# The edge softmax of a graph attention layer, moved one block ahead in three engines' orders

## The diff under test

In the third layer each step of the edge softmax is written one block (or a part of one) earlier in the orders of VectorE, TensorE and ACT. The forward sum of the softmax now belongs to the batch before the loop's, so the first batch's preparation also does `add_own` and `sum_forward` for the second. On TensorE the turn of the softmax and the turn back stand before a block's `add_up`, both turns of the one-hot matrices stand together in block 0, and both groups of `spread_er` in block 1. VectorE makes the one-hot rows in block 5 and no longer in block 4. The operations, their sizes and the buffers stay as they are.

```diff
--- before.py
+++ after.py
@@ -1539,40 +1539,43 @@
                             weigh(a, b)
                         weigh_own(a, 0)
                         average(a, 0)
+                    else:
+                        soft.add_own(dve, a)
+                        soft.sum_forward(dve, a)
 
             def batch(a, after):
                 for b in range(BATCH):
                     if b == 0 and after >= 1:
-                        soft.add_own(dve, a.plus(1))
+                        soft.sum_back(dve, a.plus(1))
                     if b == 2 and after >= 1:
                         soft.invert(dve, a.plus(1))
                     if b == 3 and after >= 2:
-                        add_logits(a.plus(2))
+                        leak_logits(a.plus(2))
+                    if b == 4 and after >= 2:
+                        soft.scan_forward(dve, a.plus(2))
                     if b == 5 and after >= 2:
-                        soft.scan_forward(dve, a.plus(2))
+                        soft.lower(dve, a.plus(2))
                     if b == 6 and after >= 2:
-                        soft.lower(dve, a.plus(2))
+                        soft.add_own(dve, a.plus(2))
                     ahead(weigh, a, b, 4, after)
-                    if b == 0 and after >= 1:
-                        soft.sum_forward(dve, a.plus(1))
                     if b == 2 and after >= 1:
                         soft.weights(dve, a.plus(1))
                     if b == 3 and after >= 2:
-                        leak_logits(a.plus(2))
-                    if b == 5 and after >= 2:
+                        soft.mask_own(dve, a.plus(2), soft.trio[:, a.q, 1, :], logits, a.i + 3)
+                    if b == 4 and after >= 2:
                         soft.scan_back(dve, a.plus(2))
+                    if b == 6 and after >= 2:
+                        soft.sum_forward(dve, a.plus(2))
                     if b == 1 and after >= RG:
                         make_place(a.plus(RG))
-                    if b == 0 and after >= 1:
-                        soft.sum_back(dve, a.plus(1))
                     if b == 2 and after >= 1:
                         soft.own_less_one(dve, a.plus(1), rows[:, a.plus(1).s, :, 0, F:ROW])
                     if b == 3 and after >= 2:
-                        soft.mask_own(dve, a.plus(2), soft.trio[:, a.q, 1, :], logits, a.i + 3)
+                        soft.take_larger(dve, a.plus(2), logits, a.i + 3)
                     ahead(weigh_own, a, b, 1, after)
-                    if b == 3 and after >= 2:
-                        soft.take_larger(dve, a.plus(2), logits, a.i + 3)
-                    if b == 4 and after >= 3:
+                    if b == 2 and after >= 2:
+                        add_logits(a.plus(2))
+                    if b == 5 and after >= 3:
                         hot.make(dve, a.plus(3))
                     ahead(average, a, b, 1, after)
 
@@ -1620,18 +1623,17 @@
 
             def batch(a, after):
                 for b in range(BATCH):
-                    ahead(add_up, a, b, 3, after)
+                    if b == 1 and after >= 1:
+                        soft.turn_back(pe, a.plus(1))
                     if b == 4 and after >= 2:
                         soft.turn(pe, a.plus(2))
+                    ahead(add_up, a, b, 3, after)
                     if b == 0 and after >= 2:
                         hot.turn(pe, a.plus(2), 0)
+                        hot.turn(pe, a.plus(2), 1)
                     if b == 1 and after >= 2:
                         spread_er(a.plus(2), 0)
-                        hot.turn(pe, a.plus(2), 1)
-                    if b == 2 and after >= 2:
                         spread_er(a.plus(2), 1)
-                    if b == 1 and after >= 1:
-                        soft.turn_back(pe, a.plus(1))
 
             over_batches(pe, first, batch)
 
@@ -1657,11 +1659,10 @@
                 for b in range(BATCH):
                     if b == 0 and after >= 2:
                         hot.copy(act, a.plus(2), 0)
+                        hot.copy(act, a.plus(2), 1)
                     if b == 1 and after >= 2:
-                        hot.copy(act, a.plus(2), 1)
-                    if b == 2 and after >= 2:
                         copy_own(a.plus(2))
-                    if b == 6 and after >= 2:
+                    if b == 5 and after >= 2:
                         soft.exponentiate(act, a.plus(2))
 
             over_batches(act, first, batch)
```

## The program it belongs to

```python
h = (x @ W).reshape(N_NODES, HEADS, HEAD_DIM)
el = jnp.einsum('nhd,hd->nh', h, al)
er = jnp.einsum('nhd,hd->nh', h, ar)
e = jax.nn.leaky_relu(el[src] + er[dst], negative_slope=NEG_SLOPE_ATTN)
m = jax.ops.segment_max(e, dst, num_segments=N_NODES)
ex = jnp.exp(e - m[dst])
s = jax.ops.segment_sum(ex, dst, num_segments=N_NODES)
a = ex / s[dst]
msg = h[src] * a[:, :, None]
out = jax.ops.segment_sum(msg, dst, num_segments=N_NODES)
out = out + b.reshape(1, HEADS, HEAD_DIM)
```

## Baseline

| | before |
|---|---|
| median of 3 runs | 5252.12 us (5248.73 to 5253.5) |
| profiled execution | 5240.44 us, span 5238.8 us |
| TensorE (PE) busy, whole span | 4876.1 us (93%) |
| VectorE (DVE) busy, whole span | 4676.3 us (89%) |
| ACT, GpSimd (POOL) busy, whole span | 2112.3 us, 2105.4 us (40% each) |
| third layer, first to last start of its sums | 2387.1 to 3147.1 us |
| 2800 to 3000 us (inside the third layer) | PE 179.93, DVE 176.84, ACT 24.38, POOL 112.38 us busy; granted clock 0.98 |

### Its profile

One profiled execution on the slowest core, in us unless ns is written; L12 is line 12 of the kernel. 1 busy time (PEld: TensorE's weight loads), 2 busy tenths in 40 slices (PEclk: granted clock), 3 DMA queues, 4 the chain that ended last, 5 costly groups with the idle time before them and its releaser, 6 DMA issues. The chain is left out here.

```text
span 5238.8 us, 107088 instructions
## 1 busy us (share of the span) xinstructions
PE 4876.1 (93%) x23802; PEld 3584.3 (68%) x23802; DVE 4676.3 (89%) x14090; ACT 2112.3 (40%) x7228; POOL 2105.4 (40%) x1778
## 2 busy tenths in 40 slices
PE   4999799999989999997899897999999988999998
PEld 3777577777767777775666664555555556888887
DVE  7998699999979999997888886888888878999998
ACT  2565355555545555551111112333333323444443
POOL 0001344444444444426555541122112116777774
PEclk9999899999989999998999998999999998999999
DMA  4666454545445545437777775767677758999997
GB/s 134 204 219 209 132 159 155 161 155 159 147 130 163 157 155 163 154 124 225 239 239 241 239 215 188 230 226 233 223 236 231 228 204 226 248 242 246 241 246 158
DMA packets 928150, 1032.31 MB, mean 197 GB/s; under 512 B 78344, under 2 KB 845184, under 8 KB 928008
## 3 DMA queue, kind: packets, MB, share of 16 engines
q1 hardware_dynamic: 787448, 846.49, 49.9%
q0 software_dynamic: 140560, 184.23, 15.5%
HBM read 691.90 MB, written 469.55 MB: 222 GB/s over the span
## 5 line engine op out<-in xcount | busy, mean ns | idle before, releaser
L1092 POOL DMA_INDIRECT kept_rows<-table,gat_place x784 | 813.7, 1038 | 932.8 <-DVE gat_mean L1174 631.0
L1929 PE MATMUL qkv_product<-w_qkv,qkv_hidden_t 128*128 128x256 f32 (+1 forms) x3136 | 1079.8, 487 | 19.3 <-DVE qkv_rows L1819 18.3
L1289 PE MATMUL gat_p_next<-kept_w_gat,gat_mean_t 128*128 128x280 f32 x3136 | 880.9, 403 | 0.0
L1929 PEld LDWEIGHTS qkv_product<-w_qkv,qkv_hidden_t 128*128 128x128 f32 x3136 | 566.4, 191 | 254.3 <-issue 190.9
L1289 PEld LDWEIGHTS gat_p_next<-kept_w_gat,gat_mean_t 128*128 128x128 f32 x3136 | 577.5, 190 | 151.4 <-DVE gat_mean_t L1181 41.1
L1768 POOL TENSOR_TENSOR kept_rows<-qkv_xin,b_o_row 128x1792 f32<-128x1792 f32 x56 | 224.3, 4006 | 937.1 <-DMA out<-kept_rows 873.6
L1428 POOL DMA_INDIRECT kept_rows<-table,gat_place x392 | 427.0, 1089 | 377.9 <-DVE gat_x_rows L1514 176.0
L1997 POOL DMA_INDIRECT kept_rows<-kv_table,dot_place x392 | 448.4, 1144 | 248.9 <-DVE dot_mean L2105 107.6
L1354 ACT COPY gat_out_rows<-gat_p_next 128x264 f32<-128x264 f32 x784 | 297.4, 379 | 602.4 <-PE gat_p_next L1289 602.4
L1271 PE MATMUL gat_p_sum<-kept_rows,gat_onehot 128*128 128x264 f32 x1568 | 504.3, 404 | 20.5 <-DVE kept_rows L1158 3.1
L1345 ACT ACTIVATE gat_mean_t<-gat_p_mean,kept_b_col 128x128 f32<-128x128 f32 x1568 | 496.0, 372 | 52.1 <-PE gat_p_mean L1280 45.8
(11 more groups left out here) (261 smaller groups left out, 9966.1 us busy)
## 6 DMA issues: line engine op xcount, KB each, us to landing
kept_rows<-table SPq DMA_DIRECT2D x168, 896.0 KB, 5.1
table<-gat_out_rows SPq DMA_DIRECT2D x112, 924.0 KB, 4.3
kv_table<-qkv_rows SPq DMA_DIRECT2D x56, 1792.0 KB, 9.5
table<-order_rows_out SPq DMA_DIRECT2D x56, 924.0 KB, 4.2
q_table<-qkv_rows SPq DMA_DIRECT2D x56, 924.0 KB, 4.3
kept_er<-q_table SPq DMA_DIRECT2D x56, 924.0 KB
x<-gat_x_rows SPq DMA_DIRECT2D x56, 896.0 KB, 5.0
dot_own_v<-kv_table SPq DMA_DIRECT2D x56, 896.0 KB, 9.3
```

The lines of the kernel that those rows point to most:

```text
L1092: pool.indirect_dma_start(rows[:, a.s, b, 0, :], None, table_in, bass.IndirectOffsetOnAxis(place[:, a.s, b:b + 1], 0), bounds_check=N - 1, ...
L1289: last = nc.tensor.matmul(p_next[q][:, 0:WCOLS], mean_t[:, ring(a, b), c, :], k.w_gat[:, layer + 1, c, :], start=(c == 0), stop=(c == 1))
L1929: last = nc.tensor.matmul(product[m][out][:, 0:cols], hidden_t[:, r, c, :], w[:, c, :], start=(c == 0), stop=(c == 1))
```

## On the chip

New time over old: 1.0124, so slower.

| | before | after |
|---|---|---|
| median | 5252.12 us (5248.57 to 5255.14, 5 runs) | 5312.37 us (5301.75 to 5331.69, 5 runs) |
| ratio | | 1.0124, 95% interval 1.011 to 1.0138 |
| profiled execution | 5240.44 us, span 5238.8 us | 5331.69 us, span 5330.1 us |
| third layer, first to last start of its sums | 2387.1 to 3147.1 us | 2389.3 to 3235.7 us |

A forecast was written before the change was run, and what follows sets the result against it. The prediction took VectorE to set the third layer's pace: waits of 0.84 and 0.5 us less 0.81 give +0.53 us a batch, some 0.7 with handovers, 38 us over 54 batches. It forecast 5290 us, range 5250 to 5322.

The forecast's parts named there:

- the two new waits: Third layer, VectorE: new waits of 0.84 us at the logit addition and 0.5 us at the forward scan, per batch.
- the wait at the reciprocal: Third layer, VectorE: 0.81 us a batch standing still for the softmax's late turn back on TensorE; should go.
- The first wait: VectorE's logit addition waits 0.84 us a batch: TensorE's path 6.39 us, including ACT's copy 0.62, against VectorE's own 5.55.
- The second wait: VectorE's forward scan waits an estimated 0.5 us, at least 0.1, while TensorE turns the logits behind two queued sums.
- The sum: Third layer: 0.84 + 0.5 - 0.81 = +0.53 us a batch, some 0.7 with handovers; 38 us over 54 batches.
- handovers: Third layer: handovers of the added steps, raising the forecast change of a batch from +0.53 to some 0.7 us.
- VectorE sets the pace: Third layer: VectorE bounds each 13.6 us batch, TensorE having caught up with it where it waits 0.41 us for weighted rows.
- The strongest way to the other side: Third layer: TensorE runs ahead, both new waits vanish, 0.81 us a batch saved, 44 us, giving 5208 us; chance of faster 0.13.

## Afterwards

### Why the prediction was right in its direction, and where it was off

The main cause: TensorE's two turns of the one-hot rows stand together and share one PSUM tile, so the second waits for ACT's copy of the first. TensorE's way to the nodes' own logits, for which VectorE's logit addition waits, thereby holds 0.85 us of each batch that it did not hold before; added alone to the old kernel, this pairing made a batch at full clock 0.85 us longer and the kernel 87 us slower (5332.65 against 5245.85 us; 46 us of it are the 0.85 us in 54 batches, and TensorE's granted clock was lower too, 0.94 in this layer). The second cause is VectorE's forward scan, which now comes before TensorE has turned the logits: 0.50 us a batch. With the second turn behind a block's sum and the scans a step later, the changed kernel took 5207.79 us, 38 us below the kernel before; so these two waits, and the clock that falls with them, are more than the whole loss.

- *Direction, the two new waits and the range* (5290 us, 5250 to 5322, by a wait at the logit addition and one at the forward scan, against the loss of the wait at the reciprocal): right. The waits stand where they were forecast, and 5312.37 us lies in the range.
- *The first wait, 0.84 us*: mis-sized. It measured 1.18 to 1.47 us in batches at full clock. It was forecast as the difference between TensorE's path from its sum to the logit addition, 6.39 us, and VectorE's own, 5.55; they measured 6.70 and 5.52 in a batch with the wait of 1.18. Two terms of TensorE's path were mis-sized. The copy's wait was put at 0.62 us, from the recorded end of the first turn to the end of the copy; but before the change TensorE's next instruction had started ahead of that recorded end (2807.82 against 2807.99 us), and counted from starts the wait is 0.84 us. And the block's sum that left the path had taken 1.18 us (2807.82 to 2809.00), not the 1.28 that was read from another. Putting a block's sum back between the turns took 0.90 us off TensorE's way, and pairing them alone cost 0.85.
- *The second wait, 0.5 us*: right. It measured 0.50 us in a batch at full clock; with the scans put a step later it was 0.18, and VectorE's part of a batch, from the logit addition to the next weighed rows, fell by 0.46 us.
- *The sum, 0.7 us a batch, 38 us*: near, in part by luck. At full clock a batch took 14.27 us instead of 13.46, 0.81 more, and 54 batches make 44 us. The two waits as measured, 1.18 and 0.50, less the 0.81, would make 0.87; the forecast had 0.53 there and added some 0.17 for handovers, which no row shows and which stood in for half of what the first wait lacked. With idle time of TensorE filled by useless transposes, and so with little loss of clock, the changed kernel took 5290.41 us, 44 us above the 5246.29 of the kernel before beside it.
- *The step that was missing, the clock*: the forecast took TensorE's idle time as costless. In the changed kernel it waits 0.68 us for the copy in each batch and idles 1.88 us in all instead of 1.34, and the mean granted clock of the layer fell from 0.99 to 0.93 in the profiled execution, the slowest of five, with single batches of 18 to 19 us. Filling the wait for the copy brought 0.99 back. This is the rest of the 60 us, some 16; the two ratios to the kernel before, 1.0124 without and 1.0093 with the filling, have intervals that touch, so this size is less sure than the clocks. The spread of the five runs over 30 us, where those of before spread over 7, goes with the clock: the slowest run was granted 0.967 over the whole program, the fastest 0.974. By the Trainium skill, "TensorE: Matmul & The Clock Gate", section "What's actually happening", a hardware monitor gates the clock by how busy the engine has recently been; the filled kernel agrees. But the amount of idle time alone does not account for the clock: with the second turn put back behind a block's sum TensorE idled 1.21 us of a batch, less than before the change, and the layer's clock was 0.96.
- *"VectorE sets the pace, and its 0.81 us at the reciprocal should go"*: the reason failed. The wait went, but it was not VectorE's to win: with the turn back alone moved forward the reciprocal waited no more, the logit addition waited 1.24 us instead, and the kernel took 5274.89 us against 5246.29 (the moved turn also brought TensorE a wait of its own for VectorE's backward sum, which made its way 0.22 us longer, and a lower clock, 0.94). A batch is a loop: TensorE's way from the weighed rows to the own logits (7.05 us before, 6.70 after), then VectorE's way from the logit addition to the next weighed rows (6.41 before, 7.57 after). While one is walked, the other engine's waits are slack. The forecast's sum came near all the same, since it added up VectorE's waits, and VectorE's work in a batch is the same before and after; the first of these waits it took from TensorE's path, against its own premise.
- *The strongest way to the other side, 5208 us with both waits gone*: not what the change did. That the changed kernel with the second turn put back behind a block's sum and the scans a step later took 5207.79 us is a coincidence of the figure: the gain was 38 us on the 5245.85 measured beside it and not 44, 0.55 us a batch and not 0.81, and it came from two edits of orders, not because TensorE ran far enough ahead.

By the Trainium skill, "PSUM — Partial Sum Buffer", section "Engine vs sequencer instructions", VectorE's queue is strictly first in, first out, and matmuls start and complete in program order. The traces agree for TensorE: it stood still 0.68 us before the second turn although a block's sum stood behind it in its queue, which ran in that place once it was written there.

Left open: the average and the addition of own powers that moved into VectorE's way (0.42 and 0.27 us long) are read from the timeline as the rest of its growth; they were not moved back alone. Why the clock falls in one batch and not in the next, and why it fell in kernels without the wait for the copy (0.96 with the second turn put back, 0.94 with the turn back alone moved forward), was not tried.

### What to carry to other kernels

Before moving steps in in-order queues, find the loop that a batch closes through the engines, and add up each engine's part of it: a wait off that loop, even one that stands first in the view of waits, is not time to win. A step that moves forward in one queue must be checked for what it now stands directly behind: here two users of one PSUM tile, and a scan behind a turn on another engine. If such a wait appears, independent work of the waiting engine, written between the two steps, can take it away: here a block's sum on TensorE and a block's weighing on VectorE, which had to be done anyway. They made a batch 0.90 and 0.46 us shorter.

### What the runs showed of the hardware

A wait of TensorE can cost more than its length. The paired turns brought a wait of 0.68 us in each batch; the granted clock of the layer fell from 0.99 to 0.93 of 2.4 GHz, and one batch of 18.9 us ran at a mean of 0.76. Six transposes that nobody reads, in that idle time, raised it to 0.99 and brought the kernel from 1.0124 to 1.0093 of the time before, some 16 us, with the same waits on VectorE. The clock does not simply follow the sum of idle time: with the second turn behind a block's sum TensorE was idle 1.21 us of a batch at full clock, before the change 1.34, and the layer's clock was 0.96 there and 0.99 before.

The recorded end of a matmul is not the time from which a wait counts: before the change the next instruction started at 2807.82 us, 0.17 us ahead of the recorded end of the turn. The copy's wait was recorded as 0.68 us of idle time and cost 0.85 us of a batch.
